# The opening of a fused attention and feed-forward layer, rebuilt, and its output block of zeros left out

## The diff under test

Parts of it, in the order of time:

- SP loads bq and bk as single rows of one partition (2 KB each), ahead of Wq, instead of copies for 128 partitions behind Wk. ACT squares them (`b_square`), and PE adds them to the channel sums by one more matmul each, so that DVE's steps over `channel_sizes` go. ACT's squares of a weight are four instructions and not one.
- POOL no longer clears `k_stack`; DVE does, before its statistics. POOL writes `v_one` ahead of the inverse deviation and no longer clears the four context tiles.
- DVE takes the channel factors from a subtraction of the two sums' bits, and scales Wq alone. POOL scales Wk and then the bias rows, and later makes `wo_low`.
- The transposed blocks of x go through the ring of the maxima (`rot`), between the two channel sums.
- PE, ACT and DVE have orders of their own: both splits, then q and k blocks 0 and 1 one after the other, in three banks (`START_BANKS`: `side`, `contexts`, `scores2`); maxima in parts of 5, 5, 6 and 12.
- SP's `fill` issues the three query parts when the query block is there, ahead of the wait for the key block. Wo is loaded after the first two fills.
- Turn 0 has no "o" items, and nothing that hung on them (statistics, normalisation, inverse, residual, stores). `middle_rows` block 0 isn't written.

```diff
+    rot_order = [(("x", t), 0) for t in range(T)] + list(rot_start(0, LEAD)) + [e for b in range(B) for n in range(STEPS) for e in rot_step(b, n)]
...
+    side_order = [(i, n) for n in range(B) for i in side_items if n > 0 or i[0] != "o"]
...
+    START_BANKS = (side, cps, work[2])
+    b_square = xT_l[0:1, 0:2, :]
+    q_size = ctx_raw[:, 0, :]
...
         load_x(0)
+        for i, bias in enumerate((bq, bk)):
+            sp.dma_start(b_row[:, i, :], bias.rearrange("(a n) -> a n", a=1)).then_inc(b_rows_in, 16)
         load_weight("q", Wq, 0)
         load_weight("k", Wk, 1)
-        for i, bias in enumerate((bq, bk)):
-            sp.dma_start(b_rows[:, i, :], bias.partition_broadcast(P)).then_inc(b_rows_in, 16)
         sp.dma_start(bv_rows[:], bv.partition_broadcast(P)).then_inc(b_in, 16)
         sp.dma_start(bo_rows[:], bo.partition_broadcast(P)).then_inc(b_in, 16)
         sp.wait_ge(const_a, STACKS_CLEAR)
+        sp.wait_ge(k_clear, 1)
...
         sp.wait_ge(w_split, 1)
         load_weight("v", Wv, 0)
-        sp.wait_ge(w_split, 2)
-        load_weight("o", Wo, 1)
...
         def fill(n, g):
 
             half = slice(64 * (g % 2), 64 * (g % 2) + 64)
             sp.dma_start(q_st[3:P:4, slots(g), :], zeros[:]).then_inc(stack_in[g % SETS], 16)
+            sp.wait_ge(side_free, side_at[("q", g // 2), n] + 1)
+            for r, (part, _) in enumerate(PRODUCTS):
+                sp.dma_start(q_st[r:P:4, slots(g), :], qkT[half, part, :]).then_inc(stack_in[g % SETS], 16)
             sp.wait_ge(side_free, side_at[("k", g // 2), n] + 1)
-            for r, (qp, kp) in enumerate(PRODUCTS):
-                sp.dma_start(q_st[r:P:4, slots(g), :], qkT[half, qp, :]).then_inc(stack_in[g % SETS], 16)
-                sp.dma_start(k_st[r:P:4, slots(g), :], qkT[half, 2 + kp, :]).then_inc(stack_in[g % SETS], 16)
+            for r, (_, part) in enumerate(PRODUCTS):
+                sp.dma_start(k_st[r:P:4, slots(g), :], qkT[half, 2 + part, :]).then_inc(stack_in[g % SETS], 16)
...
         fill(0, 0)
         fill(0, 1)
+        sp.wait_ge(w_split, 2)
+        load_weight("o", Wo, 1)
...
+                if n == 6 and b:
                     load_residual(b, 0)
                     load_residual(b, 1)
...
         pool.memset(q_st[:], -UNIT).then_inc(const_a, 1)
-        pool.memset(k_st[:], 0.0).then_inc(const_a, 1)
         pool.memset(zeros[:], 0.0).then_inc(const_a, 1)
+        pool.memset(v_one[:], 1.0).then_inc(const_a, 1)
         pool.wait_ge(const_a, 3)
         inverse_std("in", 0)
...
-        pool.memset(v_one[:], 1.0).then_inc(const_a, 1)
-        pool.memset(ctx_raw[:], 0.0).then_inc(const_a, 1)
-        pool.memset(den[:], 1.0).then_inc(const_a, 1)
-        pool.wait_ge(sizes_full, 2)
-        pool.memset(cT_h[:].bitcast(F32), 0.0).then_inc(const_a, 1)
-        pool.memset(cT_l[:].bitcast(F32), 0.0).then_inc(const_a, 1)
+        pool.wait_ge(w_in["k"], 16)
+        pool.wait_ge(factor_step, 4)
+        for c in range(KC):
+            pool.tensor_tensor(probs[:, 1, c, :], probs[:, 1, c, :], factor[:, 1, :].bitcast(F32), ALU.mult).then_inc(k_scaled, 1)
+        pool.wait_ge(b_rows_in, 32)
+        for i in range(2):
+            for o in range(O):
+                row, by = (a.rearrange("p (g u e d) -> p g e d u", g=2, u=2, e=2)
+                           for a in (b_row[0:1, i, o * P:o * P + P], factor[0:1, i, o * P:o * P + P].bitcast(F32)))
+                dst = b_turned[:, i, :].rearrange("p (g e d u o) -> p o g e d u", g=2, e=2, u=2, o=O)[:, o]
+                pool.tensor_tensor(dst, row, by, ALU.mult).then_inc(b_scaled, 1)
+        for c in range(KC):
+            pool.wait_ge(w_high, 3 * KC + c + 1)
+            pool.tensor_tensor(w_l["o"][:, c, :], probs[:, 1, c, :], w_h["o"][:, c, :].bitcast(F32), ALU.subtract).then_inc(o_low, 1)
...
-            act.activation((cT_h, cT_l)[i][:], probs[:, i], ACT.Square).then_inc(squared, 1)
+            for c in range(KC):
+                act.activation((cT_h, cT_l)[i][:, c, :], probs[:, i, c, :], ACT.Square).then_inc(squared, 1)
...
+        act.wait_ge(b_rows_in, 32)
+        act.activation(b_square, b_row[:], ACT.Square, scale=(H + 3.0) ** -0.5).then_inc(b_squared, 1)
         squares("q")
+        act.wait_ge(sizes_full, 1)
+        act.copy(q_size, work[0][:]).then_inc(q_size_out, 1)
         squares("k")
-        for item in start:
-            if item[0] == "w":
-                weight_high(item[1])
-            elif item[0] in "xqk":
-                if item == ("q", 0):
-                    act.wait_ge(b_in, 64)
-                side_high(0, item, side_at[item if item[0] == "x" else (item, 0)])
+        for t in range(T):
+            turned_high(0, t)
+        weight_high("q")
+        weight_high("k")
+        act.wait_ge(b_in, 64)
+        side_high(0, ("q", 0), side_at[("q", 0), 0])
+        side_high(0, ("k", 0), side_at[("k", 0), 0])
+        weight_high("v")
+        side_high(0, ("q", 1), side_at[("q", 1), 0])
+        side_high(0, ("k", 1), side_at[("k", 1), 0])
+        weight_high("o")
...
+        dve.memset(k_st[:], 0.0).then_inc(k_clear, 1)
...
-            dve.wait_ge(b_rows_in, 32)
-            dve.tensor_tensor(sizes[:], b_rows[:], b_rows[:], ALU.mult).then_inc(factor_step, 1)
+            dve.wait_ge(q_size_out, 1)
+            dve.wait_ge(sizes_full, 2)
+            dve.tensor_tensor(shift[:], work[1][:].bitcast(I32), q_size.bitcast(I32), ALU.subtract).then_inc(factor_step, 1)
...
+            dve.tensor_scalar(shift_bits[:], shift[:], 2.0 ** -25, None, ALU.mult).then_inc(factor_step, 1)
+            dve.wait_ge(factor_step, 2)
...
+            dve.wait_ge(factor_step, 3)
+            for c in range(KC):
+                dve.tensor_tensor(probs[:, 0, c, :], probs[:, 0, c, :], factor[:, 0, :].bitcast(F32), ALU.mult).then_inc(q_scaled, 1)
...
+        for t in range(T):
+            reduce_maxima(0, ("x", t))
+        weight_low("q")
+        weight_low("k")
+        take(0, ("q", 0))
+        take(0, ("k", 0))
+        weight_low("v")
+        reductions(0, 5)
+        take(0, ("q", 1))
+        take(0, ("k", 1))
+        dve.wait_ge(b_in, 64)
+        dve.wait_ge(const_a, ONES)
+        take(0, ("v", 0))
+        reductions(5, 10)
+        take(0, ("v", 1))
+        reductions(10, 16)
+        take(0, ("v", 2))
+        reductions(16, LEAD)
...
+                    if n == 18 and k == 1 and b:
+                        moments("out", b - 1)
+                    if n in (19, 20) and k in (1, 2) and b:
+                        normalise("out", y, yn_ready, b - 1, 2 * (n - 19) + k - 1)
...
+            starts = n == 0 and item in ahead
+            bank = START_BANKS[at % 3] if starts else side
+            behind = at - 2 if starts else at
+            if c == 0 and behind > 0:
+                pe.wait_ge(side_free, behind)
...
+        def channel_sums(i):
+            for c in range(KC):
+                pe.wait_ge(squared, i * KC + c + 1)
+                pe.matmul(work[i][:], ones[:], (cT_h, cT_l)[i][:, c, :], start=(c == 0), stop=False)
+            pe.matmul(work[i][:], ones[0:1, :], b_square[:, i, :], start=False, stop=True).then_inc(sizes_full, 1)
...
-        pe.wait_ge(w_split, 4)
+        pe.wait_ge(b_squared, 1)
+        channel_sums(0)
+        rot_item(0, ("x", 0))
+        rot_item(0, ("x", 1))
+        channel_sums(1)
+        rot_item(0, ("x", 2))
+        rot_item(0, ("x", 3))
+        whole("q", 0)
+        whole("k", 0)
+        whole("q", 1)
+        whole("k", 1)
+        maxima_products(0, 5)
+        whole("v", 0)
+        maxima_products(5, 10)
+        whole("v", 1)
+        maxima_products(10, 16)
+        whole("v", 2)
+        maxima_products(16, LEAD)
+        pe.wait_ge(side_free, side_at[("v", 1), 0] + 1)
+        pe.wait_ge(o_low, KC)
```

213 lines of the change are left out of this document (80 added, 133 removed).

## The computation

```
x = x + layernorm(attention(layernorm(x)))   # q, k, v, o projections with biases, 32 heads, softmax
x = x + layernorm(ffn(layernorm(x)))         # silu(gate) * up, down; fp8-rounded weights, 1536 wide
```

## Baseline

| what | us |
|---|---|
| median of 3 runs | 1808.19 (1803.44 to 1812.05) |
| profiled execution, its own time | 1807.42 |
| its span in the profile | 1805.6 |
| opening, to the first exponential of turn 0 | 112.36 |
| turn 0, to the first exponential of turn 1 | 133.56 |
| turn 1, to the first exponential of turn 2 | 131.85 |

### Its profile

How to read it: one execution, slowest core, us unless ns; L and a number is a source line. 1 busy time by engine, 2 the same in 40 slices (tenths; PEclk the granted TensorE clock), 3 DMA queues, 4 the chain that set the end, 5 groups by cost and what they waited for, 6 DMA issues and landing times.

```text
span 1805.6 us, 23074 instructions
## 1 busy us (share of the span) xinstructions
PE 1609.9 (89%) x8328; PEld 753.8 (42%) x8328; DVE 1296.7 (72%) x2369; ACT 875.1 (48%) x1567; POOL 489.8 (27%) x384
## 2 busy tenths in 40 slices
PE   2599999999999999999999999746699999999996
PEld 1344344344343344343343343133355555555554
DVE  6278988978978978888888889789843543453354
ACT  2236666756756756756756767622222222222222
POOL 4010420510410411411411312555522222222222
PEclk9779999999999999999999999667799999999998
DMA  2401211211211311311311210424010121021020
GB/s 94 100 13 48 85 24 51 81 28 46 84 28 43 89 27 40 90 35 30 90 42 31 83 43 22 135 64 135 12 70 3 69 70 39 32 70 48 24 93 24
DMA packets 76441, 100.91 MB, mean 56 GB/s; under 512 B 15780, under 2 KB 40356, under 8 KB 76324
## 3 DMA queue, kind: packets, MB, share of 16 engines
q1 hardware_dynamic: 76328, 99.44, 18.6%
...
## 4 chain that ended last, share of the span: by engine, by line
PE 69%; DVE 16%; issue 5%; ACT 3%; POOL 3%; SPq 2%; DMA 1%; POOLq 0%; DVEq 0%; ACTq 0%
PE side L933 19%; PE ring L1334 17%; PE contexts L1004 10%; PE down_sums L1349 9%; PE scores L992 7%; DVE maxima L785 4%; PE maxima_scores L973 4%; DVE w_magic L131 2%; DVE x_rows L743 1%; DMA k_stack<-qkT 1%; DVE ctx_raw L810 1%; SPq L422 1%; ACT probs L697 1%; POOL y L545 1%; DVE y L776 1%
## 5 line engine op out<-in xcount | busy, mean ns | idle before, releaser
L785 DVE TENSOR_REDUCE maxima<-maxima_scores 128x1 f32<-128x512 f32 x1024 | 657.5, 680 | 97.1 <-PE maxima_scores L973 92.9
L697 ACT ACTIVATE probs<-scores 128x512 f32<-128x512 f32 x1024 | 550.7, 600 | 321.5 <-PE scores L992 321.1
L973 PE MATMUL maxima_scores<-k_stack,q_stack 64*128 64x512 f16 x1024 | 327.8, 386 | 19.3 <-DVE maxima L785 19.0
L992 PE MATMUL scores<-q_stack,k_stack 64*128 64x512 f16 x1024 | 321.8, 388 | 18.3 <-ACT probs L697 16.5
L1004 PE MATMUL contexts<-probs,v_one 128*32 128x512 f32 x2048 | 279.0, 616 | 25.1 <-DVE ctx_raw L810 19.6
L1279 DVE SCALAR_TENSOR_TENSOR fuse<-ring,up_scale,gate 128x512 f32<-128x512 f32 x96 | 71.9, 749 | 263.7 <-PE ring L1334 262.3
L1180 POOL TENSOR_TENSOR fuse_low<-fuse,fuse_high 128x512 fp32r<-128x512 f32 x96 | 123.0, 1282 | 369.1 <-ACT fuse_high L1214 369.1
L992 PEld LDWEIGHTS scores<-q_stack,k_stack 64*128 64x128 f16 x1024 | 63.9, 94 | 335.6 <-ACT probs L697 223.0
L1349 PE MATMUL down_sums<-down_q,fuse_high 128*128 128x512 f32 x384 | 171.3, 446 | 27.5 <-POOL fuse_low L1180 27.5
L527 POOL TENSOR_TENSOR denominators<-denominators,reciprocals 128x512 f32<-128x512 f32 x33 | 42.2, 1280 | 499.3 <-ACT reciprocals L659 499.3
L1334 PE MATMUL ring<-xT_high_ffn,gate_q 128*128 128x512 f16 x384 | 150.6, 392 | 6.7 <-DVE xT_low_ffn L1253 6.7
...
## 6 DMA issues: line engine op xcount, KB each, us to landing
...
x_rows<-in_L_attn_hidden_states SPq DMA_DIRECT2D x9, 1024.0 KB, 5.5
...
x_rows_ffn<-middle_rows SPq DMA_DIRECT2D x9, 1024.0 KB, 5.6
x_residual_ffn<-middle_rows SPq DMA_DIRECT2D x8, 1024.0 KB, 7.8
...
```

The costliest lines, as they stand in the source:

```text
L697: act.activation(probs[:, n % 2, j, :], work[(b * (GH * STEPS) + GH * n + j) % RING][:], ACT.Exp, scale=float(D) ** -0.5).then_inc(p_full, 1)
L785: dve.tensor_reduce(maxima[:, g % 2, at:at + 1], bank[:], AX.X, ALU.max).then_inc(rot_free, 1)
L973: mm = pe.matmul(bank[:], q_st[half, s, qc * P:qc * P + P], k_st[half, s, :], start=True, stop=True)
L992: mm = pe.matmul(work[i % RING][:], k_st[half, s, c * P:c * P + P], q_st[half, s, :], start=True, stop=True)
```

## A guess before measuring

The opening was taken to be bound by a chain of waits between engines, a turn by PE with DVE close behind. 1807.42 less 40 (opening) and 8 (turn 0) gave 1759 us, range 1746 to 1772.

## Measured

Run time went down by 2.2%.

The changed kernel takes **1767.7 us** (median of 4 runs, 1764.2 to 1769.55), where the kernel before takes 1808.2 beside it: a ratio of 0.9779, 95% interval 0.9762 to 0.9796. The forecast was 1759, range 1746 to 1772. The profiled execution of the changed kernel took 1764.2, span 1762.4, which is 43.2 less than the profiled execution of before; 48 were forecast. It is the fastest of the four, 3.5 under their median, where before it was 0.8 under. By stages, each begun at its first score or first exponential: the opening gave 36.5 (40 forecast), turn 0 gave 4.2 (8 forecast), turns 1 to 6 together 0.8 and all the rest 1.8 (0 forecast for both).

A forecast was written before the change was run, and what follows sets the result against it.

The forecast's parts named there:

- the opening: Start of the kernel up to the first score: first score at 72, 40 us saved, with ends of 33 and 48.
- Statistics: Opening: deviation still at 11.15, x blocks end at 13.5 not after 21, DVE's k_stack memset costs 0.
- Factors: Opening: channel factors ready at 17.6, Wq scaled at 20.0, Wq's split done at 25.9 and Wk's at 28.3.
- Scaling: Opening: POOL's four scalings of Wk from 17.6 end at 27, between 22.9 undisturbed and 27.7 serial.
- if POOL stands behind both of DVE's sets: Opening, Wk scaling: POOL held behind two DVE sets of 2.4 each, so that it ends at 27.7.
- Biases: Opening: bias rows end at 31.8, DMAs land at 34.7; the biases, not the weights, end the wait; block at 36.2.
- the sign of being wrong: Opening: the forecast is wrong if ACT's first query block waits for PE and not for the biases.
- Fills: Opening: queries go at 36.2, keys' block 0 0.75 later; fills land at 41.4 and 45.9, when query block 1 follows.
- v blocks: Opening: v block 0 begins at 43.6; 29.4 from there to the first score, less 1 us for the clock.
- Turn 0: First turn: 8 us saved, between 5.3 and 13.3; steps 5 to 8 save 1.8, 13 to 16 3.5, others 2.7.
- with less work PE gets the low clock in turn 0: Rival, chance 0.03: turn 0's matmuls take 0.45 not 0.28, so the kernel is slower, 1817 at the worst.
- Later turns: Turns after turn 0: 0 saved, since PE's gain at one wait is lost at another; otherwise 7 x 1.1.

The follow-up runs named there:

- the four parts of the start together: Changed kernel with one bank, Wv split behind key block 1, Wo's low part on VectorE, and 8, 8 and 12 maxima again: 1779.71 us.
- both last versions: Changed kernel with query block 3 early, v blocks in pieces, Wk on VectorE, x blocks reordered: 1748.06 us; with bias rows on DVE too: 1748.73 us.

## Review

### Why the prediction was nearly right, and where it failed

Of the 8.7 between the forecast and the median, the stages of the profiled execution make about 5: the opening saved 3.5 less and turn 0 3.8 less than forecast, and what follows them took 2.6 less than before, where nothing was forecast. Another 3.5 are the profiled execution's place among the four.

**Statistics: right.** The memset on VectorE ran at 2.16 for 1.76 beside GpSimd's q_stack memset and was not held, the deviation came as before, and the x rows ended at 13.1. Undoing it cost 5.0. The Trainium skill (SBUF — State Buffer, Who interferes with whom) says that a VectorE instruction with at most one SBUF input and outside the two-port modes does not contend with GpSimd; the 1.76 agree, at half of GpSimd's 3.51 for the same tile.

**Factors: 1.3 late** (18.87 for 17.6), through ACT's copy, which waited for PE's bias product.

**Scaling: the step that was mis-sized.** I had priced Wq at 2.4 and put the whole cost of the meeting of the two engines on GpSimd ("if POOL stands behind both of DVE's sets"). The runs show that they alternate: DVE's four took 5.69 and GpSimd's 6.58, and one of each came every 1.67, where 0.61 (4.88 / 8 for DVE's eight scalings before) and 1.28 make 1.9. DVE pays as well, and DVE's was the way to the first matmul. The forecast's serial end of 27.7 was right for neither engine (24.5 and 25.6). The Trainium skill (SBUF — State Buffer, Who interferes with whom) has the two exclude each other for a whole instruction; the alternation agrees with that but for 0.2 of the 1.9. The bias rows on top made wq_low 4.0, so that cast and split of Wq together took 4.8 (26.77 to 31.56), for 3.3 forecast. With the factors' 1.3 the split ended at 31.6, not 25.9.

**Biases: the wrong one ended the wait.** The rows ended at 32.03 (31.8 forecast), but PE's query block 0 ended at 36.99, so ACT took it at 37.09. The split was 5.7 late and the block only 2.4 (38.6 for 36.2): the forecast had PE 3.6 ahead of the biases, a slack that took up most of its own error. This is what I had named as the sign of being wrong. The step that failed is the scaling above, not the biases.

**Fills: the keys and the landing.** "Block 0 follows by 0.75" left out that PE makes the key block behind the query block, 2.76; and the second fill landed 3.31 behind its last issue, not 2.0. Query block 1 came at 50.4, for 45.9: 2.4 of the 4.5 are the late query block, 1.3 the landing and only 0.8 the keys, since the queries' three issues hold SP until 40.5 anyway. The new order of a fill was worth 2.2 there and 1.1 at the first score, which no sentence of mine priced apart.

**v blocks: right in sum, by luck.** From the start of v block 0 (47.2; 43.6 forecast) to the first score took 28.1, and 28.4 were forecast, but the terms were others. v block 0 ran at the high clock under the landing of the second fill, and the rest, from 50.15, at a mean 0.71; the three blocks took 12.9, before 16.1, so that the clock gave 3.2 and not 1. What lies between and behind them fell by 1.1 and not by the 3.0 of the fewer maxima, as PE's pause of 3.1 came in. So the 3.3 by which the opening missed its 72 were there at v block 0 already.

**Where the 36.5 come from.** Undone by itself, each part moves the first score by: memsets 5.0, factors 1.1, fill order 1.1, Wk on GpSimd -3.5, the four parts of the start together 18.1. That is 21.8, if they add. The other 14.7 were not tried apart; the traces of before and after show where most of them lie. Before, Wk was scaled ahead of all casts (2.4), the bias rows stood on DVE (1.96), and all four x blocks went through one bank between 33.4, the end of the scaling, and 40.72, ACT's cast of Wq; now only x block 3 lies between them, 24.5 to 26.8: 9.4 in all. And before, PE waited between query block 0 and key block 0 for the split of Wk, which stood behind the query block; now key block 0 follows at once, at 36.99:

```profile
53.68 0.80 PE L933 MATMUL side<-xT_high,wk_high 128*128 128x512 f32 x1 [4.08 <-DVE wk_low L730]
```

Two smaller terms go either way: the memsets before held the x rows 2.1 longer than those of the run (the first row ended at 20.14, there at 17.99), and the bias rows on GpSimd cost wq_low 1.5. That makes 14.1 of the 14.7, read and not tried.

**Turn 0: the term that was mis-sized.** The sum had steps 5 to 8 at 12.9 and 13 to 16 at 14, 2.7 elsewhere. Steps 5 to 8 took 11.4 and 13 to 16 took 13.1, so more was saved than forecast. But step 9 and step 17 gave back 4.4 and 2.0, of which the low clock makes 4.3. The other 2.1 are, in step 9 at least, work that moved: the steps are cut at ACT's exponentials, and DVE fell behind these, with 14 maxima in steps 5 to 8 and not 16, and its pass over `ctx_raw` in step 9 and not ahead of it. At the high clock (the run with the old order of a fill) steps 5 to 9 together saved 1.6 and 13 to 17 saved 4.0, close to the 1.8 and 3.5 forecast. Without the low clock the turn takes 124.9, and 125.6 were forecast. The rival "with less work PE gets the low clock in turn 0" named this mechanism, and I priced it only for most of the turn; it came for 6.83 us over step 9 and 3.41 over step 17. Two experiments bear on it from both sides: with the matmuls back the low stretch is gone, and with query block 3 moved into the thin steps that of step 9 is gone, in both last versions too (5.10 each). What stays open: the same turn 0 had it in the changed kernel and in five of the experiments that leave the turn as it is, not in two others, and in part in the four parts undone together. What differs between these is what runs ahead of the turn and the moment at which the turn begins; the runs don't show how that decides. Nor do they rule out that it differs from execution to execution, as each kernel was profiled in one.

**Later turns: right.** Turns 1 to 6 took 797.8, before 798.6. That they agree so closely is chance: with the same program in these turns the experiments have 797.9 to 803.0.
